# One of two transposes of x moved from TensorE to VectorE, with x loaded a second time in blocks

### What is the reference?

```python
rgb_att = rgb + xca(heads(rgb, wq_rgb), heads(geo, wk_point), heads(geo, wv_point)) @ proj_p2r.T
geo_att = geo + xca(heads(geo, wq_point), heads(rgb, wk_rgb), heads(rgb, wv_rgb)) @ proj_r2p.T
x1 = transpose(rgb_att + geo_att)                  # rgb, geo: x and y, transposed
q, k, v = Wq @ y + bq, Wk @ y + bk, Wv @ x1 + bv   # per head
o = Wo @ (softmax(q k^T / sqrt(128)) v) + bo + x1
out = (o - mean(o)) * rsqrt(var(o) + eps) * gn_w + gn_b
```

### Which lines change?

`x` of the second batch of a pair (`b == 1`) is no longer transposed by TensorE and copied by ScalarE from the third pair on. VectorE transposes it in two halves, ahead of the scores of the pair before, from `x_blocks`: a second copy of that `x`, loaded by the sync queue in four transfers of 128 KB, two pairs ahead, with the access pattern of `load_blocks`. `raw` is still loaded whole, as the splits read it. The semaphores for the transposed `x` become one for each batch of the pair, and VectorE's `y_transpose` of the second batch moves back in its order.

```diff
         mask6 = sb("mask6", [C, 6, W32])
         raw = [sb(f"raw{n}", [C, 2, N]) for n in range(4)]
         y_blocks = [sb(f"y_blocks{n}", [C, QUADS, N // QUADS]) for n in range(4)]
+        x_blocks = [sb(f"x_blocks{n}", [C, QUADS, N // QUADS]) for n in range(2)]
         xy_hi = [sb(f"xy_hi{n}", [C, 2, N], f32r) for n in range(4)]
         xy_lo = [sb(f"xy_lo{n}", [C, 2, N], f32r) for n in range(4)]
 
...
         x_in = [sem(f"x_in{n}") for n in range(4)]
         y_in = [sem(f"y_in{n}") for n in range(4)]
         blocks_in = [sem(f"blocks_in{n}") for n in range(4)]
+        x_blocks_in = [sem(f"x_blocks_in{n}") for n in range(2)]
         x_half_in = [sem(f"x_half_in{n}") for n in range(2)]
         y_half_in = [sem(f"y_half_in{n}") for n in range(2)]
         stored = [sem(f"stored{n}") for n in range(4)]
...
         attn_zero = sem("attn_zero")
         warm_set = sem("warm_set")
         ones_set = sem("ones_set")
-        x_transposed = sem("x_transposed")
+        x_transposed = [sem(f"x_transposed{n}") for n in range(2)]
         y_early_done = sem("y_early_done")
-        xt_ready = sem("xt_ready")
+        xt_ready = [sem(f"xt_ready{n}") for n in range(2)]
         yt_ready = sem("yt_ready")
         gram_done = sem("gram_done")
         gram_ready = sem("gram_ready")
...
                 for i in range(QUADS):
                     sp.dma_start(y_blocks[n][:, i, :], blocks[i]).then_inc(blocks_in[n], 16)
 
+            def load_x_blocks(h, u):
+
+                blocks = x[4 * h + 2 * u + 1].rearrange("(i c) (a m) -> i a c m", c=W32, a=QUADS)
+                for i in range(QUADS):
+                    sp.dma_start(x_blocks[u][:, i, :], blocks[i]).then_inc(x_blocks_in[u], 16)
+
             sp.dma_start(cst[:, :], consts).then_inc(consts_in, 16)
             for i in range(2):
                 cols = slice(HALF * i, HALF * (i + 1))
...
                 n = 4 * h + 2 * u + b
                 sp.wait_ge(split_hi, 2 * n + 2)
                 sp.wait_ge(split_lo, 2 * n + 2)
-                sp.wait_ge(x_transposed, 2 * n + 2)
+                if first or b == 0:
+                    sp.wait_ge(x_transposed[b], 2 * (2 * h + u) + 2)
                 load_x(h + 1, 2 * u + b)
                 if first:
                     sp.wait_ge(y_early_done, 2 * n + 2)
                     load_y(h + 1, 2 * u + b)
+                    if b == 1:
+                        load_x_blocks(h + 1, u)
                     if u == 1:
                         load_blocks(h + 1, 2 * u + b)
                 else:
+                    if b == 1:
+                        sp.wait_ge(xt_ready[1], 2 * (2 * h + u) + 2)
+                        load_x_blocks(h + 1, u)
                     sp.wait_ge(yt_ready, 2 * n + 2)
                     load_blocks(h + 1, 2 * u + b)
                     load_y(h + 1, 2 * u + b)
...
             pe.wait_ge(consts_in, 16)
             pe.wait_ge(ones_set, TB)
 
-            def x_transpose(h, u, b, i):
-
-                slot = 2 * u + b
-                n = 2 * (4 * h + slot) + i
+            def x_transpose(h, u, i):
+
+                p = 2 * h + u
                 if i == 0:
-                    pe.wait_ge(x_in[slot], 16 * (h + 1))
-                pe.wait_ge(xt_ready, n - 1)
-                chunks = raw[slot][:, 0, :].rearrange("c (r m) -> c m r", m=CH)
+                    pe.wait_ge(x_in[2 * u], 16 * (h + 1))
+                pe.wait_ge(xt_ready[0], 2 * p - 1 + i)
+                chunks = raw[2 * u][:, 0, :].rearrange("c (r m) -> c m r", m=CH)
                 for c in range(HC):
                     mm = pe.transpose(tpx[i][:, c, :], chunks[:, HC * i + c], ident)
-                mm.then_inc(x_transposed, 1)
+                mm.then_inc(x_transposed[0], 1)
 
             def x_transpose_early(n, i):
 
...
                 elif i == 0:
                     pe.wait_ge(x_in[n], 16)
                 if n > 0:
-                    pe.wait_ge(xt_ready, 2 * n - 1 + i)
+                    pe.wait_ge(xt_ready[(n - 1) % 2], 2 * ((n - 1) // 2) + 1 + i)
                 for c in range(HC):
                     cols = slice((HC * i + c) * C, (HC * i + c + 1) * C)
                     mm = pe.transpose(tpx[i][:, c, :], raw[n][:, 0, cols], ident)
-                mm.then_inc(x_transposed, 1)
+                mm.then_inc(x_transposed[n % 2], 1)
 
             def y_transpose_early(n, i):
 
...
                 slot = 2 * u + b
                 n = 4 * h + slot
                 if begin == 0 and end == CH:
-                    pe.wait_ge(xt_ready, 2 * n + 2)
+                    pe.wait_ge(xt_ready[b], 2 * (2 * h + u) + 2)
                     pe.wait_ge(yt_ready, 2 * n + 2)
                 elif begin % HC == 0:
-                    pe.wait_ge(xt_ready, 2 * n + begin // HC + 1)
+                    pe.wait_ge(xt_ready[b], 2 * (2 * h + u) + begin // HC + 1)
                     pe.wait_ge(yt_ready, 2 * n + begin // HC + 1)
                 if begin == 0 and not (isinstance(n, int) and n < 1):
                     pe.wait_ge(gram_ready, n)
...
                     pq_products(p - 1)
                     gram_chunks(h, u, 1, 6, 8)
                 elif front:
-                    x_transpose(h, u, 0, 0)
-                    x_transpose(h, u, 0, 1)
+                    x_transpose(h, u, 0)
+                    x_transpose(h, u, 1)
                     u_products(p - 1)
                     out_half(h - 1, u, 0, 0)
                     out_half(h - 1, u, 0, 1)
                     scores(p - 1)
                     out_half(h - 1, u, 1, 0)
                     out_half(h - 1, u, 1, 1)
-                    x_transpose(h, u, 1, 0)
                     gram_chunks(h, u, 0, 0, 3)
                     z_operands(p - 1)
                     gram_chunks(h, u, 0, 3, 4)
                     z_products(p - 1)
                     gram_chunks(h, u, 0, 4, 8)
-                    x_transpose(h, u, 1, 1)
                     group_moments(p - 2)
                     m_products(p - 1, False)
                     gram_chunks(h, u, 1, 0, 4)
...
 
                 slot = 2 * u + b
                 n = 4 * h + slot
-                act.wait_ge(x_transposed, 2 * n + i + 1)
+                act.wait_ge(x_transposed[b], 2 * (2 * h + u) + i + 1)
                 if i == 0 and not (isinstance(n, int) and n < TB):
                     act.wait_ge(gram_done, n - TB + 1)
                 act.activation(t[slot][:, HC * i:HC * (i + 1), 0:C], tpx[i][:, :, :], ACT.Copy)\
-                    .then_inc(xt_ready, 1)
+                    .then_inc(xt_ready[b], 1)
 
             def keys_times_sums(p):
 
...
                     out_to_sbuf(h - 1, u, 1, 0)
                     split_high(h, u, 0, 1, back)
                     out_to_sbuf(h - 1, u, 1, 1)
-                    xt_out(h, u, 1, 0)
                     split_high(h, u, 1, 0, back)
                     z_out(p - 1)
                     gram_out(p, 0)
-                    xt_out(h, u, 1, 1)
                     split_high(h, u, 1, 1, back)
                     norm_scale(p - 2)
                     normalise(h - 1, u, 0)
...
                 dst = t[slot][:, HC * i:HC * (i + 1), C:2 * C].rearrange("p m (i c) -> p m i c", c=W32)
                 dve.transpose(dst, blocks[:, HC * i:HC * (i + 1)]).then_inc(yt_ready, 1)
 
+            def x_transpose(h, u, i):
+
+                n = 4 * h + 2 * u + 1
+                if i == 0:
+                    dve.wait_ge(x_blocks_in[u], 16 * QUADS * h)
+                    dve.wait_ge(gram_done, n - TB + 1)
+                blocks = x_blocks[u][:, :, :].rearrange("p i (c m) -> p m i c", c=W32)
+                dst = t[2 * u + 1][:, HC * i:HC * (i + 1), 0:C].rearrange("p m (i c) -> p m i c", c=W32)
+                dve.transpose(dst, blocks[:, HC * i:HC * (i + 1)]).then_inc(xt_ready[1], 1)
+
             def pq_low(p, parity):
                 dve.wait_ge(pqhi_ready, p + 1)
                 dve.tensor_tensor(pq_lo[parity][:, :, :, :].rearrange("p a s c -> p (a s c)"), mid1[:, :],
...
                     pq_low(p - 1, 1 - u)
                 elif front:
                     y_transpose(h, u, 0, 0)
+                    x_transpose(h, u, 0)
                     u3_out(p - 1)
                     y_transpose(h, u, 0, 1)
+                    x_transpose(h, u, 1)
                     half_stats(h - 1, u, 0, 0)
                     shift_scores(p - 1)
                     half_stats(h - 1, u, 0, 1)
                     softmax_out(p - 1)
-                    y_transpose(h, u, 1, 0)
                     half_stats(h - 1, u, 1, 0)
                     half_stats(h - 1, u, 1, 1)
                     half_moments(p - 2)
                     partition_moments(p - 2, u)
-                    y_transpose(h, u, 1, 1)
+                    y_transpose(h, u, 1, 0)
                     variance(p - 2, u)
                     n12_out(p - 1)
                     n3_out(p - 1)
                     c_out(p - 1, 1 - u)
+                    y_transpose(h, u, 1, 1)
```

### Where does the old version spend its time?

One profiled execution on the slowest core, in us unless ns is written; L12 is line 12 of the kernel. 1 busy time (PEld: TensorE's weight loads), 2 busy tenths in 40 slices (PEclk: granted clock), 3 DMA queues, 4 the chain that ended last, 5 costly groups with the idle time before them and its releaser, 6 DMA issues.

```text
span 349.7 us, 8291 instructions
## 1 busy us (share of the span) xinstructions
PE 335.8 (96%) x2678; PEld 281.5 (80%) x2678; DVE 230.7 (66%) x649; ACT 251.5 (72%) x410; POOL 188.9 (54%) x277
## 2 busy tenths in 40 slices
PE   6999999999999999999999999999999999999980
PEld 3788888797888889788888979888887988887760
DVE  2365694848668494866759485675948576692864
ACT  2546787778778787778878777887878787786332
POOL 0673892754819184572919467390937639092010
PEclk9899999999999999999999999999999999999995
DMA  7937566566575746556585656648575661203014
GB/s 232 382 119 243 178 201 186 205 214 236 179 275 180 274 148 219 201 189 255 180 275 177 247 174 192 254 146 272 180 221 185 199 242 49 120 0 122 0 43 200
DMA packets 29643, 66.39 MB, mean 190 GB/s; under 512 B 2368, under 2 KB 16960, under 8 KB 29632
## 3 DMA queue, kind: packets, MB, share of 16 engines
q1 hardware_dynamic: 25600, 51.57, 45.6%
q10 hardware_dynamic: 4032, 14.68, 10.7%
HBM read 49.47 MB, written 16.78 MB: 189 GB/s over the span
## 4 chain that ended last, share of the span: by engine, by line
PE 92%; DVE 3%; issue 2%; DMA 1%; ACT 1%; SPq 0%; POOLq 0%; POOL 0%
PE gacc L359 33%; PE oacc L379 9%; PE oacc L384 8%; PE oacc L380 8%; PE tpx L316 7%; PE mid L469 4%; PE mid L403 4%; PE mid L446 4%; PE mid L455 2%; PE mid L406 2%; PE mid L456 2%; DMA raw<-in_ctx 1%; PE mid L458 1%; PE mid L457 1%; PE mid L416 1%
## 5 line engine op out<-in xcount | busy, mean ns | idle before, releaser
L1013 POOL TENSOR_TENSOR xy_lo<-raw,xy_hi 128x256 fp32r<-128x256 f32 x256 | 177.8, 733 | 128.3 <-ACT xy_hi L631 128.3
L359 PE MATMUL gacc<-t 128*128 128x257 f32 x512 | 126.2, 389 | 0.8 <-ACT t L563 0.8
L359 PEld LDWEIGHTS gacc<-t 128*128 128x128 f32 x512 | 93.4, 192 | 14.8 <-issue 2.6
L631 ACT ACTIVATE xy_hi<-raw 128x1024 fp32r<-128x1024 f32 x64 | 67.1, 1051 | 0.0
L783 DVE STREAM_TRANSPOSE t<-y_blocks 128x512 f32<-128x512 f32 x56 | 64.5, 1152 | 0.0
L379 PE MATMUL oacc<-xy_hi,pq_hi 128*128 128x512 f32 x124 | 51.9, 419 | 0.4 <-ACT pq_hi L610 0.2
L380 PE MATMUL oacc<-xy_lo,pq_hi 128*128 128x512 f32 x124 | 48.9, 395 | 0.0
L563 ACT ACTIVATE t<-tpx 128x512 f32<-128x512 f32 x64 | 38.0, 597 | 9.3 <-PE tpx L329 8.4
L638 ACT ACTIVATE res<-oacc 128x512 f32<-128x512 f32 x60 | 35.7, 595 | 11.6 <-PE oacc L384 9.9
L794 DVE BATCH_NORM_STATS2 hstat<-res 128x6 f32<-128x512 f32 x60 | 39.4, 676 | 6.2 <-ACT res L638 6.2
L384 PE MATMUL oacc<-xy_hi,pq_lo 128*128 128x512 f32 x124 | 39.0, 395 | 0.0
(11 more groups left out here) (116 smaller groups left out, 427.3 us busy)
## 6 DMA issues: line engine op xcount, KB each, us to landing
raw<-in_x SPq DMA_DIRECT2D x31, 512.0 KB, 7.8
raw<-in_ctx SPq DMA_DIRECT2D x31, 512.0 KB, 9.4
y_blocks<-in_ctx SPq DMA_DIRECT2D x112, 128.0 KB
out<-res ACTq DMA_DIRECT2D x28, 512.0 KB, 6.4
out<-res SPq DMA_DIRECT2D x4, 512.0 KB, 2.6
wt<-in_weights SPq DMA_DIRECT2D x1, 896.0 KB, 6.8
raw<-in_x SPq DMA_DIRECT2D x2, 256.0 KB, 4.1
raw<-in_ctx SPq DMA_DIRECT2D x2, 256.0 KB, 5.2
```

Of the source, the lines that this page charges most:

```text
L359: mm = pe.matmul(gacc[:, 0:2 * C + 1], t[slot][:, c, C:2 * C], t[slot][:, c, :], start=(c == 0), stop=(c == CH - 1))
L631: act.activation(xy_hi[slot][:, s, :], raw[slot][:, s, :], ACT.Copy).then_inc(split_hi, 1)
L1013: piece = pool.tensor_tensor(xy_lo[slot][:, s, cols], raw[slot][:, s, cols], xy_hi[slot][:, s, cols].bitcast(f32), ALU.subtract)
```

### What were the times without the change?

| | |
|---|---|
| median of three runs | 351.82 us (349.54 to 351.96) |
| the profiled execution, time / span | 351.63 / 349.7 us |
| TensorE busy (share of the span) | 335.8 us (96%) |
| ScalarE / VectorE / GpSimd busy | 251.5 (72%) / 230.7 (66%) / 188.9 us (54%) |
| HBM read / written | 49.47 / 16.78 MB |
| loads of `y_blocks` by the sync queue | 112 of 128 KB |

### What did the forecast say?

The four DMA engines carrying block loads bound the kernel: loads end near 58 us, twelve more at 23.6 us end near 341, last x blocks land near 335, 52 us of work follow: span 387, time 389 us, 8 in 10 between 364 and 404.

### Faster or slower?

New time over old: 1.2119, so slower.

The changed kernel takes 424.72 us (median of 4 runs, 423.3 to 426.48) against 350.68 us for the kernel before in the same session: a ratio of 1.2119, with a 95% interval of 1.2074 to 1.2163. It is 74 us slower.

What follows compares the result with a forecast made beforehand.

Steps and rivals of the forecast that it cites:

- What TensorE gives back: Two half transposes per pair leave TensorE: 0.88 us a pair, 12.3 us over 14 pairs; alone, the kernel ends near 339.5 us.
- VectorE has room: VectorE can take the moved transposes, two instructions of about 1.15 us per pair.
- Four engines, always the same: Block loads seem to fall on the same four of 16 DMA engines: share 0.25 at 95 to 102 GB/s.
- The room that the four engines had: Work of the four DMA engines at 100 GB/s: 18.4 of 20.1 us a pair before, 23.6 us with the x blocks.
- The start of the sum: The third refill starts near 36 us; the x blocks before it and its own load end near 58.
- the period: After the third refill's load, twelve more at 23.6 us a pair, ending near 341 us.
- what follows the last wait: Work left after the last pair's x blocks land near 335 us: about 52 us, to a span near 387.

### Why was the prediction right in its direction and wrong in its size?

The measured time is 424.72 us; the prediction said 389 us, between 364 and 404. The main cause of the loss is the new loads: each block transfer falls on the same four DMA engines, which were already full, and the x blocks add 6 us to their work in every pair. The old kernel with these loads added and nothing reading them takes 426.66 us; the changed kernel with the x and y block transfers cut so that they spread over all engines takes 337.87 us.

- **What TensorE gives back: right.** The prediction took 0.88 us a pair, 12.3 us over 14 pairs, and 339.5 us if nothing stood against it. With the transfers spread, a pair takes 19.3 us in place of 20.2 and the kernel 337.87 us, 13.6 below the kernel before in that session. That this gain is TensorE's and not the freed transfers' is shown by spreading the y blocks in the old kernel alone: 349.66 against 349.54 us.
- **VectorE has room: right.** In the kernel with both transfers spread it does all the moved transposes, busy 167.52 of 200 us, and TensorE is busy 199.91 of them.
- **Four engines, always the same: right.** The sign was a floor in the DMA share. In the old kernel no slice of one microsecond between 41 and 284 us is below 0.23, and the lowest sit at 0.25 to 0.27 with about 97 GB/s, however many block transfers are queued. With the blocks spread, the share falls to zero. The trace also records every packet that the DMA engines move, 1 KB for a block transfer and 4 KB for a whole load or a store. In the same 243 us of the old kernel never more than seven block packets overlap; with both blocks spread it is up to 24 (between 40 and 280 us). One of the two slices that the prediction read as block loads alone, at 144 us with 102 GB/s, holds no block packets at all, but whole loads and stores; and in 17 of the 79 lowest slices (share below 0.285) whole loads are nearly alone. We read these as the part of the whole loads that falls on the four engines, left over when the other twelve are done with theirs. The Trainium skill, "DMA: Bandwidth & Descriptors", section "Why a DMA increments its semaphore by 16 and not by 1", states that a copy uses as many engines, up to 16, as divide the slowest dimension of both access patterns, and on the sync queue the lowest-numbered ones. By that rule, the 4 outermost here mean four engines for all block loads, and 32 outermost mean 16; the floor of 0.25 and its disappearance agree.
- **The room that the four engines had: the step that failed.** The prediction priced their work at 100 GB/s throughout, which made it 18.4 of 20.1 us a pair before and 23.6 us after. But they had no room: a DMA share that never falls below about a quarter is work for the four in all of the 20.2 us of a pair. In this time they moved 1.05 MB of blocks and a quarter of the other 3.15 MB, which is 91 GB/s. The changed kernel's pairs stand 26.2 us apart, the 20.2 of before and 6.0 for the 0.52 MB of x blocks; that is 90 GB/s over all that the four moved. A run bears this out: the changed kernel with the x block loads left out of the steady part, so with the old traffic, takes 347.45 us and waits for y blocks, where TensorE alone would allow 338. The packet records show where the price fell short. In the changed kernel between 40 and 370 us, block packets moved at 93 GB/s in the 40 slices of one microsecond that hold little else, and at 71 GB/s on average in the 11 slices in which the other twelve engines worked on whole loads (79 GB/s in 15 such slices of the old kernel). Why they slow down then was not tested.
- **The start of the sum: also too short.** For the span, the prediction let the loads that begin near 36 us end near 58, added a period of 23.6 us for each further pair, and let 52 us of work follow the last x blocks. The end of VectorE's wait for x blocks, in the fifth pair and in the last, in the timeline of the changed kernel (start us, us, line, idle before and what ended it):

```profile
87.73 1.10 DVE L802 STREAM_TRANSPOSE t<-x_blocks 128x512 f32<-128x512 f32 x1 [4.94 <-DMA x_blocks<-in_x]
...
375.69 1.10 DVE L802 STREAM_TRANSPOSE t<-x_blocks 128x512 f32<-128x512 f32 x1 [5.54 <-DMA x_blocks<-in_x]
```

Eleven pairs lie between them, 287.96 us or 26.18 a pair. By the prediction the first of the two would stand near 76 us (58 + 23.6 - 6) and the last near 335. So 12 us were lost up to the fifth pair. Most of that is the start: 22 us from 36 to 58 are about what the 2.1 MB of block transfers in it take at 100 GB/s, with nothing for a quarter of the whole loads, and by the packet records these blocks end near 69 us. Behind it the period lost 11 x 2.6 = 28 us, and what follows the last wait took 48.4 us in place of 52. The 37 us missing in the span are those 40 less 4.

### What carries over to other kernels?

Read the lowest slices of the DMA share, not its mean: here a floor at a quarter that was never left stood for a quarter of the engines without a pause, and half a megabyte more of that shape lengthened every pair by 6.0 us. Price the room of a shared resource by how long it is seen idle, not by bytes over the best rate (18.4 us by that sum, 20.2 in fact). And before a load is added, look at the outermost dimension of its access pattern: here the same bytes, in the same pieces and issues, made the difference between 424.72 and 337.87 us.

### What did the runs show of the hardware?

Spread over all engines is not the same as fast. An x block transfer by rows fills 32 partitions. With only the x blocks cut so, and the y blocks left as they were, the share was 1.13 and 1.14 while four of these ran, and the rate 148 to 176 GB/s. These slices lie somewhat below that, but it was not the bound: with the y blocks cut by rows too, two slices that hold nothing but such transfers, four in a row to different partitions, lie above it:

```profile
128.00:129.00 1.00, 1.00 (x9) 0.94 (x8) 0.43 (x1) 0.93 (x4) 1.00 (x3) 1.00 1.01 259
147.00:148.00 1.00, 1.00 (x8) 0.89 (x7) 0.73 (x1) 0.95 (x3) 1.00 (x2) 1.00 1.07 245
```

Over the 34 slices between 40 and 280 us that such transfers filled, they moved at 244 GB/s on average, still well below the 406 GB/s of a slice with whole loads alone (16 to 17 us in the changed kernel). What held the x blocks below that while the y blocks had the old cut, no run here settles.

TensorE's granted clock went down with its waits in the changed kernel: after 4.4 us without work at 222 us it read 0.50, the 1.2 GHz level, for some 3 us, and over the whole run of the changed kernel 0.911. No run separates its cost; the period is set by transfers that never pause, and the old kernel with the loads added shows the same mean, 0.912, at the same time.
